# The first convolution of a vision block: sums held back, loads reordered, mask rows and key heads prepared within it

### What does this kernel compute?

```python
x = x + dwconv(x, pos_w, pos_b)                          # 3x3, depthwise: the stage of the change
y = layernorm(x, ln1_g, ln1_b)                           # eps 1e-6, over the 64 channels
q, v = y @ q_w + q_b, y @ v_w + v_b
k = (y @ k_w + k_b) * SCALE
lepe = dwconv(v, lepe_w, lepe_b)                         # 5x5, depthwise
attn_w = softmax(q k^T along each row + mask_w)          # 56 x 56 a head and row
vw = attn_w v
attn_h = softmax(q k^T along each column + mask_h)
out = attn_h vw + lepe
x = x + out @ out_w + out_b
y = layernorm(x, ln2_g, ln2_b)
x = x + gelu(y @ fc1_w + fc1_b) @ fc2_w + fc2_b
```

### Which lines change?

The tiles of the bands are laid out with the channel outside and the offset `d` inside, so that finished groups of channels free a contiguous piece of `band_hi`; GpSimd clears the key heads piece by piece as groups finish, and ScalarE spreads the mask rows over them within the convolution. The input's copies into `total` are issued ahead of the small parameter loads, and the weights are loaded by ScalarE's queue. The first four groups' results are held in the `xc` tiles and folded into `total` behind groups 4, 5, 6 and 12. GpSimd cuts the masks into bfloat16 parts, TensorE transposes these into the `tr_ps` banks, and ScalarE copies the results out after its first two squares; VectorE's subtraction for the masks goes. SyncE copies the mask rows within the memory ahead of the stores of `total`. Some VectorE operations are written as tensor by tensor.

```diff
--- before.py
+++ after.py
@@ -78,7 +78,8 @@
         band = 2 * C * 128
         pixels = B * 2 * (JB + 1) * C
         self.band_hi, self.band_lo, self.inputs = sb("band_hi", band), sb("band_lo", band), sb("inputs", 4 * pixels)
-        self.t_hi, self.t_lo = (t[:, :].rearrange("p (d c m) -> p d c m", d=2, m=128) for t in (self.band_hi, self.band_lo))
+        self.t_hi, self.t_lo = (t[:, :].rearrange("p (c d m) -> p d c m", d=2, m=128) for t in (self.band_hi, self.band_lo))
+        self.band_cols = [t[:, :].rearrange("p (n w) -> p n w", w=WB) for t in (self.band_hi, self.band_lo)]
         self.x = self.inputs[:, 0:2 * pixels].bitcast(F32).rearrange("p (n s j c) -> p n s j c", n=B, s=2, c=C)
         self.x_hi, self.x_lo = (self.inputs[:, a * pixels:(a + 1) * pixels].rearrange("p (c n j) -> p c n j", n=2 * B, j=JB + 1)
                                 for a in (2, 3))
...
@@ -241,20 +244,27 @@
         self.w_b = space[0:C, at[6]:at[8]]
         self.b_wide = space[0:C, at[8]:at[10]]
         self.order = space[0:C, at[10]:at[11]]
+        self.mask_cut = cut
         self.bv_in = space[:, at[11]:at[12]]
 
-    def parameters(self, act):
+    def load_weights(self, act):
 
         for n in range(3):
             for h in range(2):
                 act.dma_start(self.wf[n][64 * h:64 * h + 64, :], self.w_d[n]).then_inc(self.par, 16)
+
+    def load_affine(self, sp):
+
         for h in range(2):
             hs = slice(64 * h, 64 * h + 64)
-            act.dma_start(self.g_c[hs, :], self.ln_g.unsqueeze(1)).then_inc(self.par, 16)
-            act.dma_start(self.b_c[hs, :], self.ln_b.unsqueeze(1)).then_inc(self.par, 16)
+            sp.dma_start(self.g_c[hs, :], self.ln_g.unsqueeze(1)).then_inc(self.par, 16)
+            sp.dma_start(self.b_c[hs, :], self.ln_b.unsqueeze(1)).then_inc(self.par, 16)
+
+    def load_biases(self, sp):
+
         for n in range(2):
-            act.dma_start(self.b_in[:, n:n + 1], self.b_d[n].unsqueeze(1)).then_inc(self.par, 16)
-        act.dma_start(self.bv_in[:, :], self.b_d[2].partition_broadcast(128)).then_inc(self.par, 16)
+            sp.dma_start(self.b_in[:, n:n + 1], self.b_d[n].unsqueeze(1)).then_inc(self.par, 16)
+        sp.dma_start(self.bv_in[:, :], self.b_d[2].partition_broadcast(128)).then_inc(self.par, 16)
 
     def ones_rows(self, act):
 
@@ -292,11 +302,11 @@
                        self.mask_f[0][64:120, a:a + 2, :].unsqueeze(2).to_broadcast([L, 2, LINES, L]),
                        ACT.Copy).then_inc(self.masked, 1)
 
-    def spread_masks(self, sp):
+    def spread_masks(self, sp, halves):
 
         sp.wait_ge(self.masked, NH // 2)
         kx = self.shared.kx
-        for w, half in ((0, 1), (1, 0), (1, 1)):
+        for w, half in halves:
             sp.dma_start(kx[w][64:120, :, CW * half:CW * half + CW],
                          kx[0][64:120, :, 0:CW]).then_inc(self.kmask_in[w], 16)
 
@@ -317,15 +327,25 @@
             pe.matmul(ps[ns, 0:1], self.order[:, :], self.b_in[:, n:n + 1], start=False, stop=True)
         pe.matmul(ps[:, C:2 * C], self.b_wide[:, :], self.wf[2][0:C, :], start=True, stop=True).then_inc(self.bias_pe, 1)
 
-    def turned_masks(self, pe, banks):
-
-        pe.wait_ge(self.mask_in, 64)
-        pe.wait_ge(self.unit, 1)
+    def cut_masks(self, pool):
+
+        pool.wait_ge(self.mask_in, 64)
+        for n in range(2):
+            full = self.mask_f[n][0:L, :, :].rearrange("p s k -> p (s k)")
+            hi, lo = (self.mask_cut[n][0:L, h, :] for h in range(2))
+            pool.tensor_copy(hi, full).then_inc(self.cut_done, 1)
+            pool.wait_ge(self.cut_done, 2 * n + 1)
+            pool.tensor_tensor(lo, full, hi, ALU.subtract).then_inc(self.cut_done, 1)
+
+    def turned_masks(self, pe, banks, ident_b):
+
+        pe.wait_ge(self.cut_done, 4)
+        pe.wait_ge(self.banks_zero, 3)
         for n in range(2):
             for h in range(2):
                 for s in range(NH):
-                    ins = pe.matmul(banks[n][64 * h:64 * h + L, L * s:L * s + L], self.mask_f[n][0:L, s, :],
-                                    self.ident[0:L, 0:L], start=True, stop=True)
+                    ins = pe.transpose(banks[n][64 * h:64 * h + L, L * s:L * s + L],
+                                       self.mask_cut[n][0:L, h, L * s:L * s + L], ident_b[0:L, 0:L])
             ins.then_inc(self.mask_pe, 1)
 
     def done(self, ins):
...
@@ -398,21 +421,17 @@
         done(dve.tensor_copy(bias[:, :], banks[2][:, 0:1]))
         done(dve.tensor_tensor(self.bv[:, :], banks[2][:, C:2 * C], self.bv_in[:, :], ALU.add))
         self.settled(dve)
-        done(dve.tensor_scalar(bias[64:128, :], bias[64:128, :], SCALE, None, ALU.mult))
-
-    def masks_high(self, act, banks):
+        done(dve.tensor_tensor(bias[64:128, :], bias[64:128, :], self.scale[64:128, :], ALU.mult))
+
+    def masks_back(self, act, banks):
 
         for n in range(2):
             act.wait_ge(self.mask_pe, n + 1)
             act.activation(self.mt[n][:, :, :], banks[n][:, 0:S8].rearrange("p (s q) -> p s q", q=L),
-                           ACT.Copy).then_inc(self.mask_hi, 1)
-
-    def masks_low(self, dve, banks):
-
-        for n in range(2):
-            dve.wait_ge(self.mask_hi, n + 1)
-            m = banks[n][:, 0:S8].rearrange("p (s q) -> p s q", q=L)
-            self.done(dve.tensor_tensor(self.mt[n][64:120], m[64:120], self.mt[n][64:120], ALU.subtract))
+                           ACT.Copy).then_inc(self.mask_out, 1)
+
+    def finished(self, dve):
+
         self.settled(dve)
         dve.wait_ge(self.both_in, 32)
         dve.sem_inc(self.read, 1)
@@ -1310,6 +1329,9 @@
     RELAY_C = 8
     BW = 7
     EARLY_RELAYS = 2
+    HELD = 4 if pos else 0
+    FOLD_AT = (4, 5, 6, 12)
+    CLEAR_AT = [-(-(2 * UW * (piece + 1)) // (4 * 2 * 128)) for piece in range(NH // 2)]
 
     PARTS = 1 if pos else 2
     WEIGHTS_AT = (2, 3, 7, 8, 9, 10)
...
@@ -1414,16 +1437,18 @@
 
             for stored in add_stored:
                 sp.wait_ge(stored, 32 * NCH)
-            if setup:
-                setup.parameters(sp)
-                setup.masks(sp)
-                later.load(sp)
             for q in range(B):
                 if pos:
                     sp.wait_ge(x_in[q], 16 * 2 * RB)
                     for h in range(2):
                         sp.dma_start(total[64 * h:64 * h + 64, q, :, :, :],
                                      x[64 * (1 - h):64 * (1 - h) + 64, q, :, h:h + JB, :]).then_inc(add_in[q], 16)
+                    if q == 0:
+                        setup.load_affine(sp)
+                    else:
+                        setup.load_biases(sp)
+                        setup.masks(sp)
+                        later.load(sp)
                 else:
                     sp.wait_ge(total_zero, q + 1)
                     for r in range(RB):
@@ -1434,13 +1459,15 @@
                 mlp.parameters(sp)
                 mlp.load_x1(sp)
             if pos:
+                setup.spread_masks(sp, ((0, 1),))
                 sp.wait_ge(conv_out, GROUPS)
+                setup.spread_masks(sp, ((1, 0), (1, 1)))
+                sp.wait_ge(folded, HELD)
                 for q in range(B):
                     for r in range(RB):
                         for s in range(2):
                             sp.dma_start(out_rows(x1_d, q, r, s),
                                          total[WB * r + 2:WB * r + 30, q, s, :, :]).then_inc(x1_out, 16)
-                setup.spread_masks(sp)
             if pos:
                 sp.wait_ge(x1_out, 16 * 2 * RB * B)
 
@@ -1455,8 +1482,7 @@
                 pool.memset(total[:, q, :, :, :].rearrange("p s j c -> p (s j c)"), 0.0).then_inc(total_zero, 1)
             identity_on(pool, ident, zeroed, unit)
 
-            for t in (t_hi, t_lo):
-                cols = t[:, :, :, :].rearrange("p k c (r w) -> p (k c r) w", w=WB)
+            for t, cols in zip((t_hi, t_lo), shared.band_cols):
                 pool.memset(cols[:, :, 0:2], 0.0).then_inc(band_zero, 1)
                 pool.memset(cols[:, :, 30:32], 0.0).then_inc(band_zero, 1)
                 for d, r2 in EMPTY:
@@ -1484,6 +1510,10 @@
             if not pos:
                 return
             pool.memset(eps[:, :], EPS).then_inc(eps_set, 1)
+            setup.cut_masks(pool)
+            for piece in range(NH // 2):
+                pool.wait_ge(conv_done, CLEAR_AT[piece])
+                setup.clear_heads(pool, shared.kx[0], piece, setup.kx_clear)
             later.selectors(pool)
             later.place(pool, copied)
             later.parts(pool, copied)
@@ -1505,9 +1535,7 @@
                 pool.tensor_tensor(r, r, r0, ALU.mult).then_inc(rs_done, 1)
 
 
-            pool.wait_ge(conv_done, GROUPS)
-            for piece in range(NH // 2):
-                setup.clear_heads(pool, shared.kx[0], piece, setup.kx_clear)
+            pool.wait_ge(conv_done, CLEAR_AT[-1])
 
             def clear_queries(piece):
 
@@ -1557,12 +1585,11 @@
```

(68 more changed lines are left out.)

### What does the profiler show before the change?

One profiled execution on the slowest core, in us unless ns is written; L12 is line 12 of the kernel. 1 busy time (PEld: TensorE's weight loads), 2 busy tenths in 40 slices (PEclk: granted clock), 3 DMA queues, 4 the chain that ended last, 5 costly groups with the idle time before them and its releaser, 6 DMA issues. The chain is left out here.

```text
span 394.5 us, 13066 instructions; the slowest of 8 cores (388.6 to 394.5 us)
## 1 busy us (share of the span) xinstructions
PE 291.1 (74%) x5350; PEld 192.7 (49%) x5350; DVE 240.5 (61%) x453; ACT 246.4 (62%) x466; POOL 161.1 (41%) x225
## 2 busy tenths in 40 slices
PE   3950950156569999889858999999939894878984
PEld 2640950142134656445434554565537794645763
DVE  5900896867656666755762656555139588688721
ACT  6991076457828767776753777666629923366971
POOL 8695065835304131322112213131027694059960
PEclk9995685565568999999997999999975596659999
DMA  3728048702657675646876657561217807000112
GB/s 76 111 53 181 4 75 157 140 8 69 155 108 171 120 166 123 151 102 132 186 144 138 151 122 169 130 136 26 43 23 173 186 13 159 7 2 21 45 44 62
DMA packets 83965, 40.27 MB, mean 102 GB/s; under 512 B 74114, under 2 KB 77826, under 8 KB 83906
## 3 DMA queue, kind: packets, MB, share of 16 engines
q1 hardware_dynamic: 81214, 37.23, 45.8%
q0 software_dynamic: 2496, 2.20, 2.1%
q10 hardware_dynamic: 196, 0.01, 0.0%
HBM read 9.08 MB, written 8.03 MB: 43 GB/s over the span
## 5 line engine op out<-in xcount | busy, mean ns | idle before, releaser
L1226 DVE TENSOR_REDUCE att_mm<-att_s_ps 128x8 bf16<-128x448 f32 x112 | 69.1, 622 | 51.1 <-PE att_s_ps L977 48.4
L1120 ACT ACTIVATE att_prob<-att_st_ps 128x448 f32<-128x448 f32 x84 | 45.1, 543 | 31.9 <-PE att_st_ps L1011 30.9
L763 POOL DMA_DIRECT2D band_lo<-att_mneg x16 | 8.3, 524 | 85.5 <-ACT att_mneg L1108 77.9
L1026 PEld LDWEIGHTS att_pvt_ps<-att_prob,set_vx 128*18 128x18 f32 x1344 | 18.9, 99 | 27.2 <-ACT set_mask_f L1120 9.6
L1026 PE MATMUL att_pvt_ps<-att_prob,set_vx 128*18 128x56 f32 x1344 | 28.1, 218 | 5.1 <-ACT set_mask_f L1120 2.6
L1102 ACT ACTIVATE att_qk_hi<-att_pj,set_bias 128x392 bf16<-128x392 f32 x28 | 16.4, 587 | 19.0 <-PE att_pj L932 18.9
L1207 DVE SCALAR_TENSOR_TENSOR att_qk_lo<-att_pj,set_bias,att_qk_hi 128x392 bf16<-128x392 f32 x28 | 17.4, 622 | 17.2 <-ACT att_qk_hi L1102 17.2
L1134 ACT ACTIVATE set_vx<-att_vf 56x224 f32<-56x224 f32 x64 | 25.9, 404 | 1.2
L1006 PE MATMUL att_st_ps<-band_hi,set_both 122*56 122x448 bf16 x112 | 21.1, 368 | 6.6 <-DMA band_hi<-att_mneg 6.6
L977 PE MATMUL att_s_ps<-band_hi,set_q_unit 120*56 120x448 bf16 x112 | 22.9, 408 | 3.9 <-DVE att_mm L1226 2.0
L932 PE MATMUL att_pj<-xn,set_w 128*64 128x392 bf16 x112 | 18.0, 402 | 10.5 <-DVE att_qk_lo L1207 5.7
(11 more groups left out here) (232 smaller groups left out, 849.8 us busy)
## 6 DMA issues: line engine op xcount, KB each, us to landing
att_k_hi<-att_qk_hi SPq DMA_DIRECT2D x16, 196.0 KB, 3.3
att_k_lo<-att_qk_lo SPq DMA_DIRECT2D x16, 196.0 KB, 3.9
inputs<-band_hi SPq DMA_DIRECT2D x4, 686.0 KB
pos_total<-inputs SPq DMA_DIRECT2D x4, 448.0 KB, 6.5
inputs<-in_x SPq DMA_DIRECT2D x16, 105.0 KB, 3.7
inputs<-v_scratch SPq DMA_DIRECT2D x16, 105.0 KB, 3.2
x_scratch<-pos_total SPq DMA_DIRECT2D x16, 98.0 KB
att_q_hilo<-att_qk_hi SPq DMA_DIRECT2D x8, 196.0 KB, 3.1
```

Source lines behind the costliest of these rows:

```text
L1026: ins = pe.matmul(pvt_ps[32 * a:32 * a + 18, n % 2, 64 * h:64 * h + L], vx[v][:, at:at + 18], prob[n % 4][:, 4 * h + a, :], start=True, st ...
L1120: act.activation(out, src, ACT.Exp).then_inc(exp_done, 1)
L1226: dve.tensor_reduce(mm[v % 2][:, NH * j:NH * j + NH], s_ps[j % 2][:, 0:S8].rearrange("p (s k) -> p s k", k=L), AX.X, ALU.max).then_inc(max ...
```

### How long did it take before?

| what | value |
| --- | --- |
| time, median of 3 runs | 399.06 us (396.57 to 404.82) |
| the profiled execution's own time | 396.55 us |
| its span on the slowest core (7) | 394.5 us |
| spans of all cores | 388.6 to 394.5 us |
| busy: PE, DVE, ACT, POOL | 74%, 61%, 62%, 41% |
| busy in 20 to 30 us: PE, DVE, ACT, POOL | 4.99, 0.50, 10.00, 9.92 us |
| busy in 30 to 40 us | 0.37, 1.14, 0.58, 4.62 us |
| busy in 40 to 50 us | 10.00, 8.06, 1.10, 0.00 us |
| busy in 60 to 70 us | 0.00, 7.11, 5.73, 5.21 us |
| mean granted clock of TensorE, core 7 | 0.835 |

### What was expected?

The prediction took the first convolution to stand on the late input copies, with mask work delaying the layer norm behind it. Its terms, 11 + 5 - 2 = 14 us off 399.06, gave 385.0 us, range 380 to 391.

### What happened to the run time?

The kernel now needs 3.0% less time.

The kernel after takes 385.81 us (median of 4 runs, 385.12 to 386.56) beside 398.54 us for the kernel before; the ratio is 0.9697, with a 95% interval of 0.965 to 0.9744, which is some 12 us. One of the four executions of the kernel before, 404.82 us, fell in the chip's slower state and the ratio leaves it out; the median of the other three is 398.03 us. The profiled execution took 385.25 us, with a span of 383.4 us on its slowest core, core 1 (377.7 to 383.4 us over the cores).

The account below looks back on a forecast made before the run.

Parts of the forecast that it names:

- The cause: First convolution: it stands on late input copies, issued at 28.08 us behind fifteen microseconds of small loads; VectorE waits 18.4 us.
- 11 us were forecast: First convolution: centring was to begin near 42 to 43 us instead of 53.7, a gain of 11 us.
- the same 14.8 us: VectorE behind the copies' landing: much the same 14.8 us, less idle bits, plus four folds replacing four sums.
- The landing: Input copies into the totals: issued right behind the input, some 11 us earlier, they should have landed near 28 us.
- 5 - 2 = 3 us were forecast: Layer norm: first square about 5 us sooner after centring; 2 us given back for GpSimd's queue before the first inverse root.
- The stores were taken to stay hidden: End of the stage: mask copies ahead of the stores of the totals should stay hidden, costing nothing.
- The rival of the forecast: End of the stage: stores behind two mask copies, or GpSimd's queue, end last, 8 us later; about 393 us, no separate chance.
- The terms gave 14 us: Whole kernel: 11 + 5 - 2 = 14 us off 399.06, with the attention behind the stage untouched and starting sooner.

### Why was the prediction right, and where its sum was off?

The prediction was 385.0 us, and 385.81 us was measured, with 398.54 for the kernel before. The direction, the cause and the total hold, but not each term, and that the total came so close is in part luck.

**The cause.** The gain comes from the order of the loads. In the kernel before, the copies of the input into the totals were issued at 28.08 us, behind some 15 us of issuing small loads on the same queue; VectorE stood 18.4 us for them, and TensorE, whose four PSUM banks were full, 14.0 us. With the new order of the loads as the only change, the kernel before fell to 385.42 us, ratio 0.9708 (0.9653 to 0.9763); the whole change has 0.9697 (0.965 to 0.9744). With the whole change but the old order of the loads, the ratio was 0.9915. So the order of the loads carries the gain. The other parts gave 3.4 to 3.6 us where the loads were late (393.0 against 396.57 us in the same series) and nothing measurable on top of the new order; by the marks attention started 0.8 us sooner without them (73.71 us against 74.53).

**The convolution: 11 us were forecast, 8.2 came.** The forecast took the centring to begin near 42 to 43 us, since from the landing of the copies VectorE would need the same 14.8 us as before, less some idle time. The landing was right: the first sum that needs the copies began at 27.46 us instead of 38.22 (means of the cores), 10.8 us sooner. With the loads' order alone the centring began at 40.85 us, 11.7 us sooner than the 52.54 of before, so for that part the step stands. But with the whole change it began at 44.35. The mis-sized term is the work behind the landing. It took 14.3 us before, 13.7 with the loads' order alone and 16.9 in the kernel after. What the forecast left out is that VectorE now works beside GpSimd, which relays the input until 32.3 us and then cuts the masks until 36.4 (core 1). With the old order of the loads put back, GpSimd did both while VectorE stood, and the same instructions of VectorE took 12.55 us. The 4.3 us between the two are nearly all in two places. The first three folds (sums of a held result and the totals) took 1.3 us each instead of 0.64, which is 2.1 us together. The part in which VectorE prepares the weights took 5.74 us instead of 3.58, beside the mask cutting. With nothing held, the centring began at 42.23 us, 2.1 us sooner, and the time was 384.01 us, against 385.81 in another series (ratios 0.9675 and 0.9697, whose intervals overlap). The remaining 1.4 us between 42.23 and 40.85 fit the mask cutting: the part of the weights took 5.75 us with it and 4.05 with the loads' order alone, and putting the clearing of the heads back behind the convolution left the centring at 44.35. No run moved the mask cutting alone.

**Behind the centring: 5 - 2 = 3 us were forecast, 3.2 came, and then 0.6 went.** With the mask rows spread over the key heads earlier, the first square did start sooner, 3.1 us behind the centring instead of 7.6 (means). And GpSimd's queue did hold the first inverse root, as forecast: it started at 53.18 us, when the queue came free, and with three clears of the queries moved behind it at 50.34 us. So the work on the key heads moved into the convolution was worth little: with it put back behind the convolution, the stage took 28.45 us from the centring to its last copy instead of 26.86, and as the stores came first again attention started only 1.0 us later. The other 1.6 us of the 3.2 lie with the other parts (the masks cut by GpSimd and turned in bfloat16, VectorE's subtraction gone); they were not taken apart.

**The stores were taken to stay hidden, and they did not.** This step failed by a small amount. Behind the copies of mask rows, three of 686 KB, the 16 stores of the totals took 19.3 us to issue instead of 9.6, and attention, which begins behind a barrier that SyncE reaches only with its stores landed, started 3.32 us behind the last copy of the stage instead of 2.73. The rival of the forecast, that the stage would end 8 us later by the stores or GpSimd's queue, had both mechanisms right and their size wrong. They show once they are freed one after the other. With three of the clears of the queries moved behind the inverse roots, the computing ended sooner (69.62 us instead of 71.21) but the gap grew to 4.39 us, and the ratio stayed at 0.9699. With the stores issued first as well, the gap fell to 2.73, attention started at 72.32 us, 2.2 us sooner than in the kernel after (0.4 of it by an earlier centring), and the kernel took 382.55 us (ratio 0.9635, 0.9566 to 0.9705). The intervals of these ratios overlap, so this rests on the marks.

**The sum.** The terms gave 14 us, and the marks show 8.2 + 3.2 - 0.6 = 10.8 us up to the start of attention. The spans of the profiled executions fell by 11.2 us on the mean of the cores (391.5 to 380.3), so the stages behind add 0.4. The median times differ by some 12 us; single executions of the kernel before differ by more than what is left between 11.2 and 12 (393.35 to 399.08 us in one series). That 14 us, some 3 more than the marks show, still gave 385.0 is luck in the starting point. The 399.06 us were the median of three executions, one of which took 404.82 us; the other two give 397.8, and in two later series the kernel before took 396.57 and 397.23 us. From 397.8 the same terms would have given 383.8 us, 2 us under the measured time.

**The slowed folds and the page on them.** A fold reads two tiles of the on-chip memory. On core 1 it takes 1.29 to 1.31 us beside GpSimd's subtractions and 0.64 to 0.68 without them; a sum that reads PSUM and one tile takes 0.62 to 0.67 us in both stretches. The Trainium skill, "SBUF — State Buffer", section "SBUF: two separate sides", says that a VectorE operation with two inputs there and a GpSimd operation that reads it share one pair of ports, which one of them holds for its whole instruction. The trace agrees with that: beside GpSimd's memory clears, which read nothing, VectorE's operations with two such inputs kept their 0.21 to 0.22 us (37.0 to 37.2 us), and beside its mask cutting a copy of the identity written as an operation with two inputs took 0.64 us instead of 0.27.

### What carries over to other kernels?

Where an engine stands for a transfer, look first at what is issued ahead of it on the same queue: here moving the large copies ahead of small loads that nobody needed yet was worth the whole gain, and a buffer that lets the engine work around the wait cost more than it gave once the wait was short (attention started 1.0 us sooner without it, while the times cannot be told apart). Check the size of the wait that is left before adding work to hide it, and put operations of VectorE that read two tiles of the on-chip memory where GpSimd is not reading that memory: moving work to an idle engine here slowed another one by some 2 us. When a stage has several ends (computing, GpSimd's queue, stores), freeing one moves the time only up to the next: compare the marks of each, and free them together.

### What did the runs show of the hardware?

SyncE issued its transfers more slowly when its queue had much work ahead: its 16 stores took 9.6 us to issue with nothing ahead of them and 19.3 us behind three copies of mask rows of 686 KB each; the issues of the small loads behind the input's copies stretched as well, from 0.58 us each to 1.79 and 2.02 us for some of them. Why is not shown. The Trainium skill, "DMA: Bandwidth & Descriptors", section "Queues, rings and completion order", says that each DMA engine consumes a queue's descriptors in order; that the gap grew from 3.32 to 4.39 us when only the computing got faster, and fell to 2.73 when the stores were issued first, agrees with that.

TensorE's granted clock fell while TensorE stood. In the kernel before it stood 14.0 us on core 7, and there its granted clock was 1.00 in 24 to 28 us, 0.52 in 28 to 36 and 0.50 (the level of 1.2 GHz) in 36 to 44, and again 1.00 (2.4 GHz) from 46 to 54 us. Right behind the landing VectorE waited three times for TensorE there, 1.9 us together. With the loads' order alone the granted clock was 1.00 from 24 to 40 us on seven of the eight cores and on its slowest core those waits were gone, which fits that the centring came 11.7 us sooner although the copies were used only 11.1 us sooner (27.14 us instead of 38.22).
